# Weights of edges spread over the partitions: one 12-row load and a selector, or four 3-row loads and four row tiles

## The chip, the cores and the metric

The kernel runs on one core of a Trainium2 chip. The metric is the device time of one launch in microseconds, over three runs. A separate execution was recorded by the hardware profiler; all rows below come from that one.

## What is computed

A graph network over 50000 nodes and 50000 edges with 128 features: first a message-passing layer with an update and a layer norm, then three graph-attention layers with four heads and a last layer norm. The change touches only how the attention weights meet the features:

```python
e = leaky_relu(alpha_s[src] + alpha_d[dst], 0.2)
m = segment_max(e, dst); ex = exp(e - m[dst])
alpha = ex / segment_sum(ex, dst)[dst]            # (edges, 4 heads)
msg = alpha[:, :, None] * h[src]                  # weight times features
out = segment_sum(msg, dst).mean(axis=1) + b      # then y + y @ skip_W + skip_b, relu
```

## The kernel before

Edges are sorted by destination and cut into 98 blocks of 512 edges. Features lie on the 128 partitions and edges along the free axis. Each attention layer runs three phases one after the other: `gather_sources` (rows of the sources, differences between source and destination features), `attention_weights` (softmax weights for all edges) and `weigh_nodes` (the weighted sums).

`attention_weights` leaves each weight as three bf16 pieces that add up to its f32 value, in a DRAM table with 12 rows a block: row 3h + n is piece n of head h. `weigh_nodes` must multiply 128 partitions of f32 differences with one weight for each edge and head, so it has to spread a row over the 128 partitions. It does that on TensorE: a product of `pieces` (12 x 512) with `sel[:, h, :]`, a 12 x 128 matrix that is 1 in the three rows of head h and 0 elsewhere, puts the sum of the three pieces of head h on all partitions of a PSUM bank of that head (`p_wide[h]`, line 2171). `sel` is made once in `make_constants` with a memset, two affine selections on GpSimd (lines 109 to 132) and a cast on VectorE (line 139).

All order is written by hand: each engine runs `sweep`, which calls its `step(j, slot)` for the blocks in turn (8 peeled blocks, a hardware loop with four blocks a turn, and the rest), with four ring slots for what is loaded. In `weigh_nodes` the steps are:

- SyncE (`load`, lines 2108 to 2127) loads two blocks ahead: pieces, difference, ends_t and goes of a block, each after a wait that its ring slot is free; in the last layer also firsts (line 2137).
- TensorE, step j: the four products of block j (each waits until VectorE has read that head's bank of block j - 1, the semaphore `scaled`); then `heads` of block j - 1: one f32 product of `ends_t` with `minus_w` (line 2183) and four with the scaled heads (line 2186), all into `p_sum`; then `turn` of block j - 2, the transposition of the new features (line 2202, in the last layer 2200). An f32 product is two records in the trace.
- VectorE, step j, layers 0 and 1: a copy of row indices `sidx` for block j - 2 (line 2260), which first waits until the row stores of block j - 4 have landed; the mask `ends_next` of block j - 2 (line 2262); four multiplications `scaled` of block j (line 2270), each after its product; the segmented scan `sums_t` of block j - 1 (line 2291), after its `p_sum`. In layer 2 there are, in addition, the totals (line 2279), moments and normalisation of earlier blocks.
- ScalarE, step j: bias and ReLU `new_t` of block j - 1 (line 2221, after the scan), then in layers 0 and 1 the copies out of `p_rows` of block j - 2 (lines 2229, 2231) and the store of `ends_next`.
- GpSimd, step j: four indirect stores of 128 rows of block j - 2 (line 2155), after those copies and after `sidx`.

Of the kernel before, what the change touches and what calls it, by code (L numbers as in the profile page):

```python
# [21 lines left out]
ALU = mybir.AluOpType  # L22
# [6 lines left out]
P = 128  # L29
# [4 lines left out]
HEADS = 4  # L34
# [13 lines left out]
SLOPE = 0.2  # L48
RW = D + 2 * HEADS
PIECES = 3  # L50


@contextmanager
# [37 lines left out]
def make_constants(nc, s):  # L91

    with phase(nc, "const", "filled", "made") as (block, q):
        @block.gpsimd
        def _(pool):
            nc.gpsimd.memset(s.ident[:, :], 0.0).then_inc(q.filled, 1)
            nc.gpsimd.memset(s.lower[:, :], 1.0).then_inc(q.filled, 1)
            nc.gpsimd.memset(s.upper[:, :], 1.0).then_inc(q.filled, 1)
            nc.gpsimd.memset(s.upper_in[:, :], 1.0).then_inc(q.filled, 1)
            nc.gpsimd.memset(s.lower_in[:, :], 1.0).then_inc(q.filled, 1)  # L100
            nc.gpsimd.memset(s.ones[:, :], 1.0).then_inc(q.filled, 1)
            nc.gpsimd.memset(s.eps[:, :], EPS)
            nc.gpsimd.iota(s.iota256[:, :], [[1, 256]], base=0, channel_multiplier=0,
                           allow_small_or_imprecise_dtypes=True).then_inc(q.filled, 1)
            nc.gpsimd.iota(s.iota_t[:, :], [[1, T]], base=0, channel_multiplier=0,
                           allow_small_or_imprecise_dtypes=True).then_inc(q.filled, 1)
            nc.gpsimd.iota(s.dummy[:, :], [[0, 1]], base=SIDE, channel_multiplier=1,
                           allow_small_or_imprecise_dtypes=True).then_inc(q.filled, 1)
            nc.gpsimd.memset(s.sel_f[:, :, :], 1.0).then_inc(q.filled, 1)
            pool.wait_ge(q.filled, 10)  # L110

            nc.gpsimd.affine_select(out=s.ident[:, :], in_=s.ident[:, :], compare_op=ALU.not_equal, fill=1.0,
                                    base=0, pattern=[[-1, P]], channel_multiplier=1).then_inc(q.made, 1)

            nc.gpsimd.affine_select(out=s.lower[:, :], in_=s.lower[:, :], compare_op=ALU.is_gt, fill=0.0,
                                    base=0, pattern=[[-1, P]], channel_multiplier=1).then_inc(q.made, 1)

            nc.gpsimd.affine_select(out=s.upper[:, :], in_=s.upper[:, :], compare_op=ALU.is_gt, fill=0.0,
                                    base=0, pattern=[[1, P]], channel_multiplier=-1).then_inc(q.made, 1)

            nc.gpsimd.affine_select(out=s.upper_in[:, :], in_=s.upper_in[:, :], compare_op=ALU.is_ge, fill=0.0,
                                    base=0, pattern=[[1, P]], channel_multiplier=-1).then_inc(q.made, 1)

            nc.gpsimd.affine_select(out=s.lower_in[:, :], in_=s.lower_in[:, :], compare_op=ALU.is_ge, fill=0.0,
                                    base=0, pattern=[[-1, P]], channel_multiplier=1).then_inc(q.made, 1)

            nc.gpsimd.affine_select(out=s.sel_f[:, :, :], in_=s.sel_f[:, :, :], compare_op=ALU.is_ge, fill=0.0,
                                    base=0, pattern=[[-PIECES, HEADS], [0, P]], channel_multiplier=1
                                    ).then_inc(q.made, 1)
            pool.wait_ge(q.made, 6)  # L130

            nc.gpsimd.affine_select(out=s.sel_f[:, :, :], in_=s.sel_f[:, :, :], compare_op=ALU.is_ge, fill=0.0,
                                    base=PIECES - 1, pattern=[[PIECES, HEADS], [0, P]], channel_multiplier=-1
                                    ).then_inc(q.made, 1)

        @block.vector
        def _(dve):
            dve.wait_ge(q.made, 7)
            nc.vector.tensor_copy(s.sel[:, :, :], s.sel_f[:, :, :])
            nc.vector.tensor_copy(s.upper_b[:, :], s.upper[:, :])  # L140
            nc.vector.tensor_copy(s.lower_in_b[:, :], s.lower_in[:, :])
            nc.vector.tensor_copy(s.ones_b[:, :], s.ones[:, :])
            nc.vector.tensor_copy(s.iota256_b[:, :], s.iota256[:, :])
# [1914 lines left out]
def weigh_nodes(nc, s, layer, differences, nodes_t, nodes_t_next, goes_table, pieces_table, slot_rows, table):  # L2058
# [7 lines left out]
    with ExitStack() as ctx:  # L2066
# [3 lines left out]
        def pb(name, shape):  # L2070
            return ctx.enter_context(nc.psum_tensor(f"{name}_n{layer}", shape, F32))

        pieces = sb("pieces", [PIECES * HEADS, RING, BLOCK], BF16)
        difference = sb("difference", [P, RING, BLOCK])
        ends_t = sb("ends_t", [P, RING, BLOCK])
        goes = sb("goes", [P, RING, BLOCK + 1], BF16)
# [18 lines left out]
        with phase(nc, f"weigh{layer}", "pieces_a", "pieces_b", "pieces_c", "pieces_d", "diff_a", "diff_b", "diff_c",  # L2095
# [12 lines left out]
            def _(sp):  # L2108
                def load(j, slot):
                    if begun(j - RING):  # L2110
                        sp.wait_ge(q.widened, HEADS * (j - RING + 1))
                        hold(sp, q.passed)
                    sp.dma_start(pieces[:, slot, :], pieces_table[bass.ds(j * PIECES * HEADS, PIECES * HEADS), :]
                                 ).then_inc(pieces_loaded[slot], 16)
                    if begun(j - RING):
                        sp.wait_ge(q.scaled, HEADS * (j - RING + 1))
                        hold(sp, q.passed)
                    sp.dma_start(difference[:, slot, :], block_rows(differences, j)).then_inc(diff_loaded[slot], 16)
                    if begun(j - RING):
                        sp.wait_ge(q.headed, j - RING + 1)  # L2120
                        hold(sp, q.passed)
                    sp.dma_start(ends_t[:, slot, :], block_rows(nodes_t, j)).then_inc(nodes_loaded[slot], 16)
                    if begun(j - RING):
                        sp.wait_ge(q.scanned if last else q.masked, j - RING + 1)
                        hold(sp, q.passed)
                    sp.dma_start(goes[:, slot, :], row_of(goes_table[bass.ds(BLOCK * j, BLOCK + 1)]
                                                          ).to_broadcast([P, BLOCK + 1])
                                 ).then_inc(goes_loaded[slot], 16)
# [35 lines left out]
            def _(pe):  # L2164
                def step(j, slot):
                    if live(j):
                        landed(pe, pieces_loaded, j, slot, 1)
                        for h in range(HEADS):
                            if begun(j - 1):
                                pe.wait_ge(q.scaled, HEADS * (j - 1) + h + 1)  # L2170
                            nc.tensor.matmul(p_wide[h][:, :], s.sel[:, h, :], pieces[:, slot, :], start=True, stop=True  # L2171
                                             ).then_inc(q.widened, 1)
                    if live(j - 1):
                        heads(j - 1, (slot - 1) % RING)
                    if live(j - 2):
# [122 lines left out]
def build(nc, x, src, dst, w, out):  # L2298
# [17 lines left out]
    with ExitStack() as ctx:  # L2316
# [14 lines left out]
        s.lower_in_b = sb("lower_in_b", [P, P], BF16)  # L2331
        s.ones_b = sb("ones_b", [P, P], BF16)
        s.iota256_b = sb("iota256_b", [P, 256], BF16)
        s.sel_f = sb("sel_f", [PIECES * HEADS, HEADS, P])
        s.sel = sb("sel", [PIECES * HEADS, HEADS, P], BF16)
        s.disorder = sb("disorder", [1, 1], I32)
        s.pairs = sb("pairs", [P, T, 2], I32)
        s.source = sb("source", [P, T])
# [97 lines left out]
```

## Time and profile before

| | us |
|---|---|
| median of 3 runs | 8046.36 |
| lowest, highest | 8045.18, 8051.36 |
| the profiled execution's own time | 8075.63 |
| its span, first to last instruction | 8074.0 |
| weigh_nodes of layer 0, 1, 2 (stretches of the trace) | 704, 700, 685 |
| TensorE, VectorE, GpSimd busy in the whole span | 5448.4, 4030.7, 4861.7 |
| mean granted TensorE clock | 0.849 of full speed |

The profiled execution is 29.3 us above the median, so sums over the trace are made against 8075.63 and then moved by that amount. Busy time of an engine is the union of its instructions; what an engine waited for, and what released it, stands in the views of waits and in the timelines, in which a bracket at a row's end gives the idle time before it and its releaser.

### The profile page before, as it was taken

To read this page: it belongs to the slowest core of one execution; us is meant where nothing else is said; L and a number is where in the kernel's file an instruction comes from. 1 tells how busy PE (TensorE), PEld (TensorE's weight loads), DVE (VectorE), ACT (ScalarE), POOL (GpSimd) and SP (SyncE) were. 2 spreads that over 40 slices of the span, in tenths; PEclk is the share of its full clock that TensorE was granted. 3 is DMA by queue.
4 is the path that set the end of the run, shared out by engine and by line. 5 is a ranking of instruction groups with operands and counts; after the bars stand their busy time and mean duration, and the time that the engine had idled before them with its cause. 6 is when DMAs were issued, how large, how long until landed. Compare 5 with 4: busy or idle time off the path is not lost. (4 is left out here: it accounts for less than half of the span.)

```text
span 8074.0 us, 105335 instructions
## 1 busy us (share of the span) xinstructions
PE 5448.4 (67%) x20613; PEld 3143.9 (39%) x20613; DVE 4030.7 (50%) x11639; ACT 1918.3 (24%) x4441; POOL 4861.7 (60%) x4632
## 2 busy tenths in 40 slices
PE   0355555555588888866637997773999666654887
PEld 0233333333355555544423443442444323221333
DVE  1344444444222222234466664446666455558998
ACT  0122222222244444422211222331222222221111
POOL 0477777777577777766634556772555544432555
PEclk9677777778799999988878998886999777777999
DMA  7433333333233333349954455883455566643554
GB/s 293 48 59 59 59 59 59 59 60 60 72 110 106 105 102 103 101 148 296 294 168 130 155 162 174 269 276 100 145 157 163 171 193 194 195 145 88 152 161 136
DMA packets 797321, 1127.55 MB, mean 140 GB/s; under 512 B 179130, under 2 KB 418170, under 8 KB 794899
## 3 DMA queue, kind: packets, MB, share of 16 engines
q1 hardware_dynamic: 480409, 616.85, 25.4%
q0 software_dynamic: 189824, 275.36, 15.9%
q10 hardware_dynamic: 127008, 234.48, 7.6%
q8 instruction: 24, 0.39, 0.0%
q14 instruction: 56, 0.46, 0.0%
HBM read 665.08 MB, written 508.96 MB: 145 GB/s over the span
## 5 line engine op out<-in xcount | busy, mean ns | idle before, releaser
L1691 POOL DMA_INDIRECT src_rows_g<-x_rows,gidx_g x1176 | 1236.9, 1052 | 741.1 <-issue 323.3
L2155 POOL DMA_INDIRECT x_rows<-rows_n,sidx_n x784 | 781.9, 997 | 884.5 <-ACT node_scores L2231 561.4
L2186 PE MATMUL p_sum_n<-scaled_n,gat_f 128*128 128x512 f32 x2352 | 1080.3, 603 | 0.0
L2270 DVE TENSOR_TENSOR scaled_n<-difference_n,p_wide_n 128x512 f32<-128x512 f32 x1176 | 726.9, 679 | 36.6 <-DMA difference_n<-differences 35.9
L752 POOL DMA_INDIRECT sums_out<-rev_rows,ridx x392 | 636.2, 1623 | 161.1 <-issue 145.8
L2186 PEld LDWEIGHTS p_sum_n<-scaled_n,gat_f 128*128 128x128 f32 x2352 | 457.0, 194 | 583.0 <-issue 553.0
L2155 POOL DMA_INDIRECT out<-normal_n,sidx_n x392 | 381.3, 973 | 492.4 <-DVE normal_n L1137 395.9
L1728 PE MATMUL p_alone_g<-alone_in_g,mean_w 128*128 128x512 f32 x588 | 420.0, 804 | 217.7 <-ACT alone_g L1770 171.8
L831 PE MATMUL hid<-w_edge,x_t 128*128 128x256 f32 x1568 | 519.2, 464 | 0.0
L741 POOL DMA_INDIRECT x_src<-in_x,gidx x392 | 392.4, 1001 | 182.3 <-issue 118.6
L2221 ACT ACTIVATE new_t_n<-sums_t_n,bias_cols 128x512 f32<-128x512 f32 x294 | 212.1, 722 | 1216.9 <-DVE sums_t_n L2291 1216.9
L922 DVE TENSOR_TENSOR hidden<-hid,b_edge 128x256 f32<-128x256 f32 x392 | 166.5, 425 | 666.3 <-PE hid L831 666.3
L822 PE MATMUL node_counts<-in_block,in_row 128*128 128x392 bf16 x392 | 149.0, 380 | 482.6 <-DVE in_block L911 481.8
L2171 PE MATMUL p_wide_n<-pieces_n,sel 12*128 12x512 bf16 x1176 | 349.6, 384 | 177.5 <-DMA pieces_n<-pieces_table 130.1
L1849 DVE TENSOR_TENSOR difference_g<-dst_t_g,p_src_g 128x512 f32<-128x512 f32 x294 | 202.2, 688 | 526.2 <-PE p_src_g L1715 288.6
L1285 POOL DMA_INDIRECT ins<-sums_in,in_places x392 | 378.8, 966 | 135.0 <-issue 118.5
L1164 POOL DMA_INDIRECT slot_rows<-new_rows,places x392 | 385.6, 984 | 121.9 <-issue 117.3
L1770 ACT ACTIVATE alone_g<-p_alone_g,bias_cols 128x512 f32<-128x512 f32 x588 | 374.4, 682 | 330.7 <-PE p_alone_g L1728 173.0
L741 POOL DMA_INDIRECT x_dst<-in_x,gidx x392 | 377.8, 964 | 119.4 <-issue 116.7
L1728 PE MATMUL p_alone_g<-alone_g,mean_w 128*128 128x512 f32 x588 | 404.1, 811 | 2.3 <-ACT alone_g L1770 2.3
L812 PE MATMUL turned<-ident,x_src 128*128 128x128 f32 x392 | 143.2, 365 | 376.2 <-DVE src L901 374.1
L1437 DVE TENSOR_TENSOR total_rows<-base_rows,p_new 128x512 f32<-128x512 f32 x98 | 67.3, 687 | 641.3 <-PE p_new L1343 641.3
(324 smaller groups left out, 11007.0 us busy)
## 6 DMA issues: line engine op xcount, KB each, us to landing
alone_in_g<-x_first_t SPq DMA_DIRECT2D x294, 256.0 KB
differences<-difference_g ACTq DMA_DIRECT2D x294, 256.0 KB
difference_n<-differences SPq DMA_DIRECT2D x294, 256.0 KB
ends_t_n<-nodes_t SPq DMA_DIRECT2D x294, 256.0 KB, 3.2
x_rows<-alone_rows_g ACTq DMA_DIRECT2D x196, 272.0 KB
nodes_t<-ends_next_n ACTq DMA_DIRECT2D x196, 256.0 KB
ends_t_g<-nodes_t SPq DMA_DIRECT2D x196, 256.0 KB
goes_g<-goes_table SPq DMA_DIRECT2D x294, 128.2 KB
```

The lines of the kernel that those rows point to most:

```text
L741: pool.indirect_dma_start(to[:, half, k, :], None, x[:, :], bass.IndirectOffsetOnAxis(ap=gidx[:, half, k, j:j + 1], axis=0)).then_inc(gath ...
L752: pool.indirect_dma_start(sums_out[:, :], bass.IndirectOffsetOnAxis(ap=ridx[:, half, k:k + 1], axis=0), rev_rows[:, half, k, :], None, com ...
L831: mm = nc.tensor.matmul(hid[b][:, 0, 0:2 * D], x_t[:, b, j, :], s.w_edge[:, j, :], start=j == 0, stop=j == 1)
L1164: pool.indirect_dma_start(slot_rows[:, :], bass.IndirectOffsetOnAxis(ap=places[:, slot, c:c + 1], axis=0), new[:, slot, c, :], None, bound ...
L1285: pool.indirect_dma_start(ins[:, slot, c, :], None, sums_in[:, :], bass.IndirectOffsetOnAxis(ap=in_places[:, slot, c:c + 1], axis=0)).then ...
L1691: pool.indirect_dma_start(rows[:, slot, c, :], None, x_rows[:, :], bass.IndirectOffsetOnAxis(ap=gidx[:, slot, c:c + 1], axis=0)).then_inc( ...
L1728: nc.tensor.matmul(p_alone[k][:, :], s.mean_w[:, k, :], alone_t[k - 1][:, place % 2, :] if k else alone_in[:, place, :], start=True, stop=True
L1770: nc.scalar.activation(alone_t[k][:, place, :], p_alone[k][:, :], ACT.Identity if k == LAYERS - 1 else ACT.Relu, bias=s.bias_cols[:, k:k + ...
L2155: pool.indirect_dma_start(table[:, :], bass.IndirectOffsetOnAxis(ap=sidx[:, slot, c:c + 1], axis=0), normal[:, slot, c, :] if last else ro ...
L2171: nc.tensor.matmul(p_wide[h][:, :], s.sel[:, h, :], pieces[:, slot, :], start=True, stop=True).then_inc(q.widened, 1)
L2186: mm = nc.tensor.matmul(p_sum[place][:, :], s.gat_f[:, layer, h * D:(h + 1) * D], scaled[:, place, h, :], start=False, stop=h == HEADS - 1)
L2270: v.tensor_tensor(scaled[:, slot, h, :], difference[:, ring, :], p_wide[h][:, :], ALU.mult).then_inc(q.scaled, 1)
```

## The change

`pieces` becomes a tile of 128 partitions, of which the three rows of head h lie at partitions 32h to 32h + 2. SyncE loads them with one DMA for each head. The product of head h takes its moving operand from those three partitions, its weights from the same three partitions of the matrix of ones `ones_b`, and runs on the row tile of the array that begins at row 32h. TensorE waits for four DMAs of a ring slot instead of one. `sel` and `sel_f` and the instructions that made them are gone.

```diff
+QUAD = 32
...
-            nc.gpsimd.memset(s.sel_f[:, :, :], 1.0).then_inc(q.filled, 1)
-            pool.wait_ge(q.filled, 10)
+            pool.wait_ge(q.filled, 9)
...
-            nc.gpsimd.affine_select(out=s.sel_f[:, :, :], in_=s.sel_f[:, :, :], compare_op=ALU.is_ge, fill=0.0,
-                                    base=0, pattern=[[-PIECES, HEADS], [0, P]], channel_multiplier=1
-                                    ).then_inc(q.made, 1)
-            pool.wait_ge(q.made, 6)
-
-            nc.gpsimd.affine_select(out=s.sel_f[:, :, :], in_=s.sel_f[:, :, :], compare_op=ALU.is_ge, fill=0.0,
-                                    base=PIECES - 1, pattern=[[PIECES, HEADS], [0, P]], channel_multiplier=-1
-                                    ).then_inc(q.made, 1)
-
         @block.vector
         def _(dve):
-            dve.wait_ge(q.made, 7)
-            nc.vector.tensor_copy(s.sel[:, :, :], s.sel_f[:, :, :])
+            dve.wait_ge(q.made, 5)
...
-        pieces = sb("pieces", [PIECES * HEADS, RING, BLOCK], BF16)
+        pieces = sb("pieces", [P, RING, BLOCK], BF16)
...
-                    sp.dma_start(pieces[:, slot, :], pieces_table[bass.ds(j * PIECES * HEADS, PIECES * HEADS), :]
-                                 ).then_inc(pieces_loaded[slot], 16)
+                    for h in range(HEADS):
+                        sp.dma_start(pieces[QUAD * h:QUAD * h + PIECES, slot, :],
+                                     pieces_table[bass.ds(j * PIECES * HEADS + h * PIECES, PIECES), :]
+                                     ).then_inc(pieces_loaded[slot], 16)
...
-                        landed(pe, pieces_loaded, j, slot, 1)
+                        landed(pe, pieces_loaded, j, slot, HEADS)
                         for h in range(HEADS):
                             if begun(j - 1):
                                 pe.wait_ge(q.scaled, HEADS * (j - 1) + h + 1)
-                            nc.tensor.matmul(p_wide[h][:, :], s.sel[:, h, :], pieces[:, slot, :], start=True, stop=True
-                                             ).then_inc(q.widened, 1)
+                            part = slice(QUAD * h, QUAD * h + PIECES)
+                            nc.tensor.matmul(p_wide[h][:, :], s.ones_b[part, :], pieces[part, slot, :], start=True,
+                                             stop=True, tile_position=(QUAD * h, 0)).then_inc(q.widened, 1)
```

SyncE's queue at the start of `weigh_nodes` of layer 0, before (ISA and DMA rows stand in the order of issue; line numbers are those of each kernel):

```order
L2107 UNCONDITIONAL_BRANCH
L2113 DMA pieces_n<-pieces_table 12x512
L2118 DMA difference_n<-differences 128x512
L2122 DMA ends_t_n<-nodes_t 128x512
L2126 DMA goes_n<-goes_table 128x513
L2113 DMA pieces_n<-pieces_table 12x512
```

The same place of the changed kernel:

```order
L2097 UNCONDITIONAL_BRANCH
L2104 DMA pieces_n<-pieces_table 3x512 x4
L2110 DMA difference_n<-differences 128x512
L2114 DMA ends_t_n<-nodes_t 128x512
L2118 DMA goes_n<-goes_table 128x513
L2104 DMA pieces_n<-pieces_table 3x512 x4
```

Between the first piece of one block and the difference of the same block stand four issues instead of one, in each block; the products on TensorE keep their places, four in a row ahead of those for `p_sum`.

GpSimd's queue in `make_constants`, before:

```order
L107 IOTA dummy_row 128x1
L109 MEMSET sel_f 12x512
L112 AFFINE_SELECT ident<-ident 128x128
L115 AFFINE_SELECT lower<-lower 128x128
L118 AFFINE_SELECT upper<-upper 128x128
L121 AFFINE_SELECT upper_in<-upper_in 128x128
L124 AFFINE_SELECT lower_in<-lower_in 128x128
L127 AFFINE_SELECT sel_f<-sel_f 12x512
L132 AFFINE_SELECT sel_f<-sel_f 12x512
L57 UNCONDITIONAL_BRANCH
```

And in the changed kernel:

```order
L108 IOTA dummy_row 128x1
L112 AFFINE_SELECT ident<-ident 128x128
L115 AFFINE_SELECT lower<-lower 128x128
L118 AFFINE_SELECT upper<-upper 128x128
L121 AFFINE_SELECT upper_in<-upper_in 128x128
L124 AFFINE_SELECT lower_in<-lower_in 128x128
L58 UNCONDITIONAL_BRANCH
```

Three instructions are gone, and the selection of `lower_in` is the last before VectorE's casts.

## Rows read from the trace of the kernel before

**Rows 1.** Busy by stretches, weigh_nodes of layers 0 and 2: length, PE, PEld, DVE, ACT, POOL; clock

```profile
4276.00:4980.00 704.00, 656.40 (x2156) 317.51 (x2155) 428.25 (x690) 141.81 (x490) 392.07 (x394) 0.97 0.48 151
...
7367.00:8052.00 685.00, 608.87 (x1762) 254.26 (x1761) 653.44 (x1935) 100.54 (x195) 369.65 (x380) 0.98 0.55 155
```

**Rows 2.** Line L2171: its loads and products (ns min/median/max); last row: who waited for it

```profile
L2171 PEld LDWEIGHTS p_wide_n<-pieces_n,sel x1176: 90/91/147, 4275.9 to 8036.1; 12*128 12x128 bf16 x196
L2171 PE MATMUL p_wide_n<-pieces_n,sel x1176: 374/374/629, 4275.9 to 8036.3; 12*128 12x512 bf16 x196
...
  DVE scaled_n L2270: 0.7, 1
```

**Rows 3.** Line L2186, the sums: the one row of who waited for it (us, times)

```profile
  DVE sums_t_n L2291: 23.9, 16
```

**Rows 4.** Waits of VectorE in layer 0, 4276 to 4980: us in total, times, longest

```profile
DVE sidx_n L2260 <- DMA x_rows<-rows_n,sidx_n: 246.6, 96, 4.2
...
DVE sums_t_n L2291 <- PE p_sum_n L2186: 7.5, 6, 4.8
```

**Rows 5.** Timeline of VectorE in layer 1: start us, us, instruction [idle before <-releaser]

```profile
6033.67 0.17 DVE L2260 COPY sidx_n<-slot_plan_sb 128x4 int32 x1 [2.27 <-DMA x_rows<-rows_n,sidx_n]
...
6034.43 2.47 DVE L2270 TENSOR_TENSOR scaled_n<-difference_n,p_wide_n 128x512 f32<-128x512 f32 x4
6036.82 1.27 DVE L2291 TENSOR_TENSOR_SCAN sums_t_n<-goes_n,sums_t_n,p_sum_n 128x512 f32<-128x512 bf16 x1
...
6047.45 0.17 DVE L2260 COPY sidx_n<-slot_plan_sb 128x4 int32 x1 [2.42 <-DMA x_rows<-rows_n,sidx_n]
```

**Rows 6.** Timeline of ScalarE in layer 1: the last copy of a block

```profile
6039.49 0.21 ACT L2231 COPY node_scores<-p_rows_n 128x16 f32 x1
```

**Rows 7.** Timeline of GpSimd in layer 1: the last of a block's four stores

```profile
6044.43 0.97 POOL L2155 DMA_INDIRECT x_rows<-rows_n,sidx_n  x1 [0.30 <-issue]
```

**Rows 8.** Timeline of TensorE in layer 1: last product, the heads' sum, the turn

```profile
6030.27 0.38 PE L2171 MATMUL p_wide_n<-pieces_n,sel 12*128 12x512 bf16 x1 [0.21 <-DVE scaled_n L2270]
...
6031.54 3.60 PE L2186 MATMUL p_sum_n<-scaled_n,gat_f 128*128 128x512 f32 x8
6034.98 1.09 PE L2202 MATMUL p_rows_n<-turn_att,new_t_n 128*128 128x136 f32 x8
```

**Rows 9.** Timelines of TensorE and, last row, VectorE in layer 2

```profile
7688.08 0.66 PE L2200 MATMUL p_rows_n<-ident,new_t_n 128*128 128x128 f32 x4 [0.80 <-DVE totals_n L2279]
7688.67 1.03 PE L2171 MATMUL p_wide_n<-pieces_n,sel 12*128 12x512 bf16 x4
...
7690.59 3.60 PE L2186 MATMUL p_sum_n<-scaled_n,gat_f 128*128 128x512 f32 x8
...
7696.38 1.28 DVE L2291 TENSOR_TENSOR_SCAN sums_t_n<-goes_n,sums_t_n,p_sum_n 128x512 f32<-128x512 bf16 x1
```

**Rows 10.** Timelines of SyncE and, last row, TensorE at the start of layer 0

```profile
4274.28 0.31 SPq L2113 DMA_DIRECT2D pieces_n<-pieces_table  x1
...
4275.98 0.40 SPq L2113 DMA_DIRECT2D pieces_n<-pieces_table  x1
...
4279.59 1.88 PE L2171 MATMUL p_wide_n<-pieces_n,sel 12*128 12x512 bf16 x4 [1.81 <-DVE scaled_n L2270]
```

**Rows 11.** Waits of SyncE in layer 0, 4276 to 4980: us in total, times, longest

```profile
SPq L84 <- DVE ends_next_n L2262: 419.1, 94, 6.0
```

**Rows 12.** Timeline of the constants: GpSimd's last shared selection, VectorE's cast of upper

```profile
4.42 0.28 POOL L124 TENSOR_SCALAR_AFFINE_SELECT lower_in<-lower_in 128x128 f32<-128x128 f32 x1
...
6.37 0.21 DVE L140 CAST upper_b<-upper 128x128 bf16<-128x128 f32 x1
```

**Rows 13.** Layer 1: a stretch as in rows 1; timelines of TensorE and VectorE there

```profile
5927.40:5930.70 3.30, 3.30 (x5) 1.51 (x5) 0.90 (x1) 1.45 (x5) 0.72 (x1) 0.50 0.87 266
...
5929.44 4.25 PE L2186 MATMUL p_sum_n<-scaled_n,gat_f 128*128 128x512 f32 x8
...
5933.93 1.27 DVE L2291 TENSOR_TENSOR_SCAN sums_t_n<-goes_n,sums_t_n,p_sum_n 128x512 f32<-128x512 bf16 x1
```

More of the change, by code:

```diff
@@ L2333, in build @@
         s.iota256_b = sb("iota256_b", [P, 256], BF16)
-        s.sel_f = sb("sel_f", [PIECES * HEADS, HEADS, P])
-        s.sel = sb("sel", [PIECES * HEADS, HEADS, P], BF16)
         s.disorder = sb("disorder", [1, 1], I32)
```

## The prediction

> **What bounds the kernel now.** The change works in three stages, weigh_nodes of layers 0, 1 and 2, each some 700 us for 98 blocks. I read first the table by stretches [rows 1]: TensorE is busy 656 of layer 0's 704 us at a granted clock of 0.97, VectorE 428, GpSimd 392; in layer 2 VectorE is busy 653 of 685. So TensorE looks like the bound of layers 0 and 1, and the spreading products, 374 ns each, 1176 in all [rows 2], look like a place to save. But busy time does not say who waits for whom. The view of line L2171 does: in the whole run VectorE waited for a spread product once, 0.7 us [rows 2]. The view of line L2186 adds 23.9 us in 16 cases in which it waited for the sums behind them [rows 3]. In layer 0's table of waits, VectorE waited 246.6 us over 96 blocks for row stores to land, and 7.5 us for TensorE, 4.8 of them in one wait [rows 4]. TensorE is busy, and hardly ever late.
>
> What sets a block's 6.9 us in layers 0 and 1 is a loop without TensorE, read from three timelines in layer 1. The copy of indices (sidx, L2260) waits until the stores of two blocks earlier have landed. It runs at 6033.67; the mask and then scaled (6034.43) follow, then the scan (6036.82, 1.27 us) [rows 5]; ScalarE's activation and its copies of the block before end at 6039.70 [rows 6]; GpSimd's four indirect stores, which wait for those copies, end at 6045.40 [rows 7]; the next sidx of the same buffer starts at 6047.45 [rows 5]. As a sum: 0.76 (sidx and mask) + 2.39 (scaled) + 1.27 (scan) + 1.61 (ScalarE) + 5.70 (GpSimd) + 2.05 (landing) = 13.78 us for two blocks, 6.89 for one.
>
> TensorE stands beside it [rows 8]. Its last product of a block waits for scaled (0.21 us before 6030.27), so it starts no earlier however fast the others are. The sum that follows ends at 6035.14, its scan starts at 6036.82: 1.68 us of slack. In layer 2 VectorE's own queue is the bound. There TensorE's turn waits 0.80 us for VectorE's totals, the four products take 1.03 us, the sum ends at 7694.19, and its scan starts at 7696.38: 2.2 us of slack [rows 9].
>
> **The products.** Back to back, four take 1.03 us, so one starts each (1.03 - 0.37) / 3 = 0.22 us. If the four run side by side, up to 0.66 us less of TensorE per block, 294 times: 194 us. In layers 0 and 1 much of it cannot even appear, as the fourth product stays tied to scaled; in all three stages it goes into slack, so I take **0**. The cover is the loop and VectorE's queue; with both gone, the 194 us would show.
>
> The weight load and the change of array tiling around the four appear in no row. At least 0, if loads run ahead as now; at most one bf16 load of 0.09 us [rows 2] and one whole product time of 0.37 us for waiting until the array is empty, about 0.5 us a block. I take 0.3, between the two, since both sides of the four products are touched. It lies on the path from scaled through the fourth product and the sum to the scan, where 1.68 us is free: cost 0 too, with 1.4 us of slack left.
>
> The Trainium skill (TensorEngine Tiling (Array Packing), Key Properties) says that changing the tiling mode drains TensorE, and this change makes two such switches a block. By that rule the 0.3 is real and its low end is not; the sum stays the same, and no row of before shows a drain.
>
> **The loads.** SyncE issues four DMAs of three partitions instead of one of twelve. An issue takes 0.31 to 0.40 us [rows 10], with its address step some 0.45. That is 3 x 0.45 = 1.35 us more of SyncE's queue in a block, ahead of the issues for difference, ends_t, goes and, in layer 2, firsts, and whoever waits for these is VectorE or TensorE two blocks later. SyncE waits 419.1 us of layer 0 for the mask [rows 11], 4.3 us a block: it absorbs 1.35. The bytes and the rows of 1 KB stay. What three more completions do to the landing of the stores is not in the trace; from below 0, from above the difference between two neighbouring waits for landing, 2.27 and 2.42 us [rows 5], 0.15 us for 98 turns of the loop in two layers, 15 us. I take 0, since by the code's shapes the four small DMAs carry 12 KB beside 640 KB of other loads.
>
> At a stage's start nothing absorbs it. The pieces of block 1 are issued 1.70 us after those of block 0, and TensorE's first sum stands behind their products, which take 1.88 us at 4279.59 [rows 10]. Six more issues lie ahead of their last piece, 6 x 0.42 = 2.5 us; the large loads ahead of it shift by half as much. So the products of block 1 start 1.3 to 2.5 us later, but side by side they shrink from 1.88 to about 0.7, and those of block 2 give back 0.6 before the loop forms. Net -0.5 to +0.7 us a stage, 0.1 taken, in three stages: **+0.3**.
>
> **The constants.** Without sel, GpSimd drops a memset and two selections, and VectorE's casts wait only for lower_in. That selection ends at 4.70; the cast of upper started at 6.37 [rows 12] and could start at about 4.75, 1.6 us earlier, and the memset that goes too brings that to about 2: **-2**. The zeroing that follows waits for this phase. From above 0, if the transfers behind swallow it.
>
> **The clock.** The granted clock is 0.97 and 0.98 of 2.4 GHz in these stages [rows 1]. One stretch at 0.50 (1.2 GHz) is in the rows, from 5927.40; the sum then took 4.25 us, ended at 5933.69, and its scan started at 5933.93: 0.24 us was left [rows 13]. With 0.3 us more on that path such an event holds the scan by 0.06 us, with 0.5 us by 0.26. TensorE will also pause more, so such stretches will be more frequent. I take 12 more in each of layers 0 and 1 at 0.2 us: **+5**; ends 0 (the scan is never held) and 40.
>
> **Sum**: 0.3 - 2 + 5 = +3 us on the profiled execution's own 8075.6 us (span 8074.0), so 8079. That execution lies 29.3 us above the median of the runs, 8046.4; the time to expect is 8049.
>
> **Rivals.**
> (a) *TensorE is the bound and the products run side by side*: 194 us less, 7852. For it: 656 of 704 us busy. Against it: VectorE waited for TensorE 23.9 + 0.7 us in the whole run; if all of that vanished, with the constants' 2 us, the time would be 8020. Chance of over 16 us faster: 5%. TensorE: Matmul & The Clock Gate (Part 3) of the Trainium skill gives a speedup of 3.07 for four row tiles of 512 columns. As an estimate by that figure four products would take 0.29 us, and the saving would still fall into slack.
> (b) *The lower clock turns the slack into a wait*, the other side. TensorE's pause in a block of layers 0 and 1 grows, and it falls to 1.2 GHz in many of them. At that rate the sum's path takes 1.4 us longer (what 1.68 us of slack shrank to 0.24), against the 1.4 us left, and the scan, which lies on the loop, is held 0.1 to 0.5 us each time. It decides once a third of the 196 blocks is hit, 65 x 0.25 = 16 us; all of them at 0.4 give 78 us, 8124. Chance 13%.
> (c) *The change does not do what it says*: the four do not overlap and each exposes its load, 4 x (0.37 + 0.09) = 1.9 us instead of 0.9. TensorE's block is now 1.92 (products and minus_w, rows at 7688.67 and 7690.59) + 3.44 (the sum, 6031.54 to 6034.98) + 1.09 (the turn), about 6.4 us [rows 8, 9], and would be 7.4, 0.5 above the loop: 98 us in two layers, and in layer 2 some 35 us more: about 8180. For it: no row shows two products at once. Chance 5%.
> (d) The forecast, that slack takes it all: 77%.
>
> **How the numbers follow.** A measurement of this kernel can tell 0.2%, 16 us. Within that lies (d): 0.77. Faster is (a), 0.05; slower are (b) and (c), 0.18. The range goes down to 8034, the clock's term at 0, the starts at -1.5, and 9 of the 24 us of waits for TensorE gone, and up to 8074, the clock's term at 30 instead of 5. That leaves out (a), (c) and the upper half of (b).
>
> **What would show it.** Right: scaled still starts each 6.9 us; sidx waits for stores within 15 us of 246.6 in layer 0; in layer 2 the turn waits longer for totals, 1.1 to 1.4 us instead of 0.8; the casts start 2 us earlier. Wrong: the scans wait for TensorE's sums more than 20 us in a stage, scaled waits for the products at all in mid-stage, the sidx waits shrink together with the stage, or the granted clock falls under 0.9 while the stage grows.

## The result and the profile after

The changed kernel is slower: median 8076.2 us against 8052.1 us (16 runs of each), ratio 1.0028 with a 95% interval of 1.0015 to 1.0042. The forecast was 8049 with a range up to 8074. It started from the 8046.4 us of three runs of the kernel before; sixteen runs put that kernel at 8052.1. The change costs 24 us where the forecast had 3, and the range reached 28 us above its base, so the time lies outside it only by what the base moved. Single executions spread widely, 8026 to 8072 before and 8050 to 8098 after, so a difference of 20 us needs a dozen runs, and one profile shows the mechanism rather than the size.

The four products do run side by side where nothing holds them apart. This is TensorE's timeline in layer 2 of the changed kernel, to be set beside [rows 9]:

```profile
7707.42 0.66 PE L2193 MATMUL p_rows_n<-ident,new_t_n 128*128 128x128 f32 x4 [1.43 <-DVE totals_n L2272]
7708.02 0.39 PE L2164 MATMUL p_wide_n<-pieces_n,ones_b 3*128 3x512 bf16 x4
7708.34 1.12 PE L2176 MATMUL p_sum_n<-ends_t_n,minus_w 128*128 128x512 f32 x2
7709.30 3.60 PE L2179 MATMUL p_sum_n<-scaled_n,gat_f 128*128 128x512 f32 x8
```

All four take 0.39 us where they took 1.03, and the next product starts 0.32 us after the first of them (0.96 before). From the start of the last of the four to the start of the next product it is 0.305 us before and 0.315 us after (medians of 291 blocks), and from the turn's last record to the first of the four it is 0.21 us on both sides in these blocks. So emptying the array or an exposed weight load adds at most 0.01 us. TensorE then waits longer for VectorE's totals, 1.43 us instead of 0.80: in layer 2 the whole saving is a longer pause.

In layers 0 and 1 each product waits until VectorE has read its bank, and all four start within 0.02 us of each other in only 25 and 26 of 97 blocks (75 in layer 2). This is a block of layer 0 of the changed kernel:

```profile
4615.00 0.38 PE L2164 MATMUL p_wide_n<-pieces_n,ones_b 3*128 3x512 bf16 x1
...
4616.79 0.39 PE L2164 MATMUL p_wide_n<-pieces_n,ones_b 3*128 3x512 bf16 x1 [0.21 <-DVE scaled_n L2263]
```

The mean time from the first of the four to the next product fell there only from 1.39 us to 1.26 and 1.21.

VectorE's waits in layers 0 and 1 (us in total, times, longest), beside [rows 4]; the first three rows are layer 0, the others layer 1:

```profile
DVE sidx_n L2253 <- DMA x_rows<-rows_n,sidx_n: 241.5, 92, 5.6
DVE sums_t_n L2284 <- PE p_sum_n L2179: 19.6, 11, 4.8
...
DVE ends_next_n L2255 <- ACT new_t_n L2214: 6.9, 14, 0.7
...
DVE sidx_n L2253 <- DMA x_rows<-rows_n,sidx_n: 237.2, 90, 5.6
DVE sums_t_n L2284 <- PE p_sum_n L2179: 23.5, 15, 3.9
...
DVE ends_next_n L2255 <- ACT new_t_n L2214: 6.4, 11, 0.8
```

The loop over the stores is still the largest wait, but the scan's waits for TensorE's sums grew from 7.5 to 19.6 us in layer 0. For the whole run they grew from 23.9 [rows 3] to 49.1 us in 28 cases:

```profile
  DVE sums_t_n L2284: 49.1, 28
```

From the first to the last of the scaled in a stage this execution took 687.9, 691.8 and 670.0 us, against 673.6, 676.6 and 673.3 before: 14 and 15 us longer in layers 0 and 1, 3 us shorter in layer 2.

The loop of two blocks can be cut into its links, as the prediction does. These are means over blocks 6 to 93 of a stage, in us:

| | sidx to scaled | scaled to scan | scan to first store | four stores | landing | two blocks |
|---|---|---|---|---|---|---|
| before, layer 0 | 0.70 | 2.41 | 3.70 | 4.97 | 2.12 | 13.90 |
| change, layer 0 | 0.77 | 2.55 | 3.72 | 4.96 | 2.20 | 14.20 |
| before, layer 1 | 0.70 | 2.41 | 3.69 | 4.96 | 2.16 | 13.92 |
| change, layer 1 | 0.77 | 2.62 | 3.71 | 4.97 | 2.24 | 14.31 |

About half of the growth of 0.30 and 0.39 us lies between scaled and scan, where the scan waits for TensorE; the landing of the stores adds 0.08 us, and the stretch with the mask, which waits for ScalarE, 0.07.

One of the held scans, with the stretch by windows (as [rows 1]; the clock is the third figure from the right) and the timelines of TensorE and VectorE:

```profile
4632.90:4636.10 3.20, 3.20 (x5) 1.34 (x4) 2.91 (x5) 0.99 (x5) 1.01 (x2) 0.50 0.72 254
...
4632.41 5.29 PE L2179 MATMUL p_sum_n<-scaled_n,gat_f 128*128 128x512 f32 x8
...
4633.81 2.47 DVE L2263 TENSOR_TENSOR scaled_n<-difference_n,p_wide_n 128x512 f32<-128x512 f32 x4
4637.75 1.28 DVE L2284 TENSOR_TENSOR_SCAN sums_t_n<-goes_n,sums_t_n,p_sum_n 128x512 f32<-128x512 bf16 x1 [1.47 <-PE p_sum_n L2179]
```

The sum took 5.29 us instead of 3.60, with the clock at 1.2 GHz in part of it, and the scan was held 1.47 us. In [rows 13] the same event left 0.24 us over. The trace's granted clock shows 13 such falls in layer 0 and 17 in layer 1, against 4 and 6 before (counted from 10 us into a stage).

The constants went as forecast. VectorE's casts begin at 4.27; that of upper began at 6.37 [rows 12]:

```profile
4.27 0.23 DVE L130 CAST upper_b<-upper 128x128 bf16<-128x128 f32 x1 [4.27 <-POOL lower_in L124]
```

### The profile page after: what moved, and what is told of

It is laid out like the page before. It is cut to its first block and busy times, and to the rows that moved or that the text cites. A ratio compares the mean times of both kernels' runs of the same rounds, so it can differ in the third digit from the quotient of the medians.

```text
span 8093.2 us, 107788 instructions
## 1 busy us (share of the span) xinstructions
PE 5390.3 (67%) x20613; PEld 3133.8 (39%) x20613; DVE 4037.1 (50%) x11638; ACT 1919.0 (24%) x4441; POOL 4853.1 (60%) x4629
## 5 line engine op out<-in xcount | busy, mean ns | idle before, releaser
L2179 PE MATMUL p_sum_n<-scaled_n,gat_f 128*128 128x512 f32 x2352 | 1115.2, 619 | 0.0
L2164 PE MATMUL p_wide_n<-pieces_n,ones_b 3*128 3x512 bf16 x1176 | 245.6, 390 | 221.2 <-DMA pieces_n<-pieces_table 137.6
L2284 DVE TENSOR_TENSOR_SCAN sums_t_n<-goes_n,sums_t_n,p_sum_n 128x512 f32<-128x512 bf16 x291 | 370.3, 1272 | 36.6 <-PE p_sum_n L2179 35.7
```

Of the source, the lines that this page charges most:

```text
L2179: mm = nc.tensor.matmul(p_sum[place][:, :], s.gat_f[:, layer, h * D:(h + 1) * D], scaled[:, place, h, :], start=False, stop=h == HEADS - 1)
L2284: v.tensor_tensor_scan(sums_t[:, place, :], goes[:, (ring - 1) % RING, 0:BLOCK], p_sum[place][:, :], sums_t[:, 1 - place, BLOCK - 1:BLOCK] ...
```

## The experiments

Two theories stood at the start. *Clock*: TensorE pauses more, falls to 1.2 GHz more often, and each fall holds the scan. *Loads*: the three additional issues delay something that the loop waits for. Later a third was added, a rhythm of the loop in which a fall costs more. Ratios are against the kernel before, run on the same chips, and can differ a little from the quotient of the medians. Where e12 to e14 ran, the kernel before took 8066.3 us, so a median is compared only with the one beside it.

| run | edit | median us, runs | before there, runs | ratio, 95% |
|---|---|---|---|---|
| the change | | 8076.2, 16 | 8052.1, 16 | 1.0028 (1.0015 to 1.0042) |
| e1 | before + four loads | 8072.9, 12 | 8052.8, 35 | 1.0025 (1.0011 to 1.0038) |
| e2 | change + 6 fillers | 8058.3, 12 | 8052.8, 35 | 1.0003 (0.9989 to 1.0017) |
| e3 | change + 3 fillers | 8067.0, 12 | 8052.8, 35 | 1.0012 (0.9995 to 1.0028) |
| e4 | before + 3 fillers | 8056.5, 12 | 8052.8, 35 | 0.9999 (0.9989 to 1.0010) |
| e5 | before + eight loads | 8088.9, 6 | 8054.4, 17 | 1.0043 (1.0027 to 1.0058) |
| e6 | change, pieces issued late | 8075.4, 12 | 8054.4, 17 | 1.0019 (1.0004 to 1.0033) |
| e7 | change, two blocks a load | 8104.5, 6 | 8054.4, 17 | 1.0062 (1.0042 to 1.0082) |
| e8 | change + ring of four | 7815.6, 5 | 8054.4, 17 | 0.9701 (0.9688 to 0.9713) |
| e9 | before + ring of four | 7941.4, 4 | 8053.0, 15 | 0.9866 (0.9851 to 0.9881) |
| e10 | e9 + four loads | 7945.6, 4 | 8053.0, 15 | 0.9864 (0.9849 to 0.9879) |
| e11 | e1 + 3 fillers | 8063.4, 11 | 8053.0, 15 | 1.0017 (1.0005 to 1.0030) |
| e12 | before, short products | 8069.1, 12 | 8066.3, 29 | 1.0004 (0.9989 to 1.0019) |
| e13 | e6 + 6 fillers | 8074.6, 11 | 8066.3, 29 | 1.0006 (0.9993 to 1.0020) |
| e14 | before + four loads, late | 8087.4, 12 | 8066.3, 29 | 1.0022 (1.0008 to 1.0036) |

**e1, four loads alone.**

```diff
-                    sp.dma_start(pieces[:, slot, :], pieces_table[bass.ds(j * PIECES * HEADS, PIECES * HEADS), :]
-                                 ).then_inc(pieces_loaded[slot], 16)
+                    for h in range(HEADS):
+                        sp.dma_start(pieces[PIECES * h:PIECES * h + PIECES, slot, :],
+                                     pieces_table[bass.ds(j * PIECES * HEADS + h * PIECES, PIECES), :]
+                                     ).then_inc(pieces_loaded[slot], 16)
...
-                        landed(pe, pieces_loaded, j, slot, 1)
+                        landed(pe, pieces_loaded, j, slot, HEADS)
```

> The kernel before with one edit: the twelve rows of pieces come in four DMAs of three rows (to partitions 3h), TensorE waits for all four; products, sel and constants as before. Clock theory (the changed kernel lost its 24 us because TensorE pauses more in layers 0 and 1, falls to 1.2 GHz in 13 and 17 stretches instead of 4 and 6, and then holds the scan): no change, ratio 1.000 within 0.0015, scan's waits for the sums 7 to 9 us a stage, scaled to scaled 6.94 us a block. Load theory (three more issues and completions a block delay loads or the landing of the row stores that the loop waits for): ratio 1.002 to 1.003, 7.1 us a block in layers 0 and 1, with the scan's waits still under 9 us.

1.0025: the loads alone cost about what the change costs, and the clock theory's forecast of no change fell. The profiled execution took 8051.3 us, the shortest of its twelve, and its stages took 675.9 and 677.2 us, so they do not show the 20 us. It does show something new, in VectorE's timeline in layer 0:

```profile
4602.73 2.47 DVE L2272 TENSOR_TENSOR scaled_n<-difference_n,p_wide_n 128x512 f32<-128x512 f32 x4
...
4610.35 0.25 DVE L2262 COPY sidx_n<-slot_plan_sb 128x4 int32 x1 [3.74 <-DMA x_rows<-rows_n,sidx_n]
...
4611.11 2.47 DVE L2272 TENSOR_TENSOR scaled_n<-difference_n,p_wide_n 128x512 f32<-128x512 f32 x4
...
4615.39 0.17 DVE L2262 COPY sidx_n<-slot_plan_sb 128x4 int32 x1 [0.62 <-DMA x_rows<-rows_n,sidx_n]
...
4616.17 2.47 DVE L2272 TENSOR_TENSOR scaled_n<-difference_n,p_wide_n 128x512 f32<-128x512 f32 x4
```

Scaled starts 8.4 and then 5.1 us apart, where before 84 and 85 of a stage's 97 intervals lay between 6.1 and 7.7. Intervals under 5.6 us number 35 and 32 in its two stages, 2 and 3 before, and 21 and 16 in the changed kernel. The waits for the stores alternate, 3.74 and 0.62 us. In the short half VectorE comes straight from one block to the next and TensorE's slack is gone: the lower tenth of the slack between a sum's end and its scan, outside falls, is 0.05 us here and 1.0 before. Its stages had 5 and 7 falls to 1.2 GHz, hardly more than before, but in layer 0 all five held the scan by 1.47 us or more; before, four held it by 0.15 to 0.43. The landing of the stores is not longer here: its mean is 1.98 us in layer 0, against 2.12 before. In SyncE's timelines the issue of difference follows the first one of pieces by 1.86 us instead of 0.59; why that brings the uneven rhythm, no run shows.

**e2 and e3, filler products in the change.** With n = 6 and n = 3, in layers 0 and 1:

```diff
+                    if live(j) and begun(j - 1) and not last:
+                        if begun(j - 3):
+                            pe.wait_ge(q.scanned, j - 2)
+                        for _ in range(n):
+                            nc.tensor.matmul(p_sum[(slot - 1) % 2][:, 0:256], s.ones_b[:, :], s.iota256_b[:, :],
+                                             start=True, stop=True)
                     if live(j):
                         landed(pe, pieces_loaded, j, slot, HEADS)
```

> The changed kernel with six products of 256 bf16 columns (ones_b by iota256_b, some 0.64 us at 2.4 GHz) ahead of the four spreading products of each block in layers 0 and 1, into the bank of p_sum that the next sum starts afresh; layer 2 as in the change. TensorE does about as much as before the change and more than the changed kernel. Clock theory: stretches at 1.2 GHz fall from 13 and 17 to at most 6 a stage, the scan's waits fall from some 20 us to under 10, 6.95 us a block, the time is that of the kernel before, ratio 0.998 to 1.001. Load theory, or a cost of switching the tiling: more work on TensorE cannot help, ratio 1.003 or above.

> As the six-product filler, with three products (0.32 us). Clock theory: between the two, ratio 1.000 to 1.002, 5 to 10 stretches at 1.2 GHz a stage. Load theory: as the change, 1.003.

With six fillers the changed kernel became faster, though TensorE had more to do: 1.0003, whose interval only just meets the change's. With three, 1.0012 points the same way, but is not told apart from the change. With six, the falls went to 0 and 2, the scan's waits to 5.6 and 10.1 us, close to what the clock theory said, and the stages took 674.5 and 676.6 us, as before the change. The short intervals stayed (36 and 42), so the rhythm alone is not the cost.

**e4, fillers in the kernel before** (the same edit, n = 3).

> The kernel before with three filler products (0.32 us) ahead of the spreading products in layers 0 and 1; TensorE's block is 6.4 + 0.3 = 6.7 us against the loop's 6.9. Clock theory: its 4 and 6 stretches at 1.2 GHz shrink towards 0 to 3, the scan waits a few us less, ratio 0.998 to 1.000. If instead TensorE's own time had been close to the bound: ratio above 1.002, the scan waits more than 10 us a stage.

0.9999 (0.9989 to 1.0010), with 1 and 2 falls: in its even rhythm the kernel before loses nothing to the clock that this measurement can tell.

**e5, eight loads** (each of the four cut into two halves of the columns; TensorE waits for all eight).

```diff
+                    for h in range(2 * HEADS):
+                        cols = slice(BLOCK // 2 * (h % 2), BLOCK // 2 * (h % 2 + 1))
+                        sp.dma_start(pieces[PIECES * (h // 2):PIECES * (h // 2) + PIECES, slot, cols],
+                                     pieces_table[bass.ds(j * PIECES * HEADS + (h // 2) * PIECES, PIECES), cols]
+                                     ).then_inc(pieces_loaded[slot], 16)
```

> The kernel before with the pieces of a block in eight DMAs (three rows of 256 columns each) instead of one: seven extra issues, 3.2 us of SyncE's queue, against three and 1.35 us in the four-load kernel that measured 1.0025. Load theory (what the extra issues do to the big loads behind them, or their completions to the stores' landing, costs in proportion): 1.004 to 1.007, landing of the stores clearly above 2.1 us. Theory that the four loads cost nothing in steady state and only the clock does: 0.999 to 1.002. A cost of chance (which of two rhythms the loop falls into) would give 1.001 to 1.004 without order.

1.0043, 34 us: more loads, more cost. The short intervals number 44 and 38, the falls 13 and 11, the scan's waits 28 and 25 us. This kernel's TensorE has exactly the work of before, so falls to 1.2 GHz come with the rhythm too, not only with less work. The landing is no longer than before (means 2.04 and 2.08 us); the loop grew by 0.22 and 0.23 us between scaled and scan and by 0.18 and 0.16 between sidx and scaled. The load theory had expected a landing clearly above 2.1 us, so its price came true and its path did not.

**e6, pieces issued late.** The wait and the four issues of pieces moved behind difference and ends_t, ahead of the wait for the mask:

```diff
-                    for h in range(HEADS):
-                        sp.dma_start(pieces[QUAD * h:QUAD * h + PIECES, slot, :],
...
                     sp.dma_start(ends_t[:, slot, :], block_rows(nodes_t, j)).then_inc(nodes_loaded[slot], 16)
+                    for h in range(HEADS):
+                        sp.dma_start(pieces[QUAD * h:QUAD * h + PIECES, slot, :],
```

> The changed kernel with the four issues of pieces moved behind difference and ends_t of the same block, ahead of SyncE's wait for the mask, where the queue idles; so difference and ends_t are issued as early after the mask as before the change. Load theory by position (large loads issued 1.3 us later meet the row stores that the loop waits for): 1.000 to 1.0015, landing back at 2.1 us. Clock theory: as the change, 1.002 to 1.004, 12 or more stretches at 1.2 GHz a stage. Completion theory (each DMA's completion costs wherever it stands): as the change.

1.0019, not told apart from the change. The uneven rhythm is gone (2 short intervals a stage) and with it the falls (5 and 4), but the landing of the stores is longer: from the end of a block's fourth store to the sidx that waits for it the median is 2.34 and 2.33 us, against 2.08 and 2.10 before.

**e7, one load for two blocks.**

```diff
+                    if slot % 2 == 0:
...
+                        for h in range(HEADS):
+                            sp.dma_start(pieces[QUAD * h:QUAD * h + PIECES, slot:slot + 2, :],
+                                         by_block[h][:, bass.ds(j, 2), :]).then_inc(pieces_loaded[slot // 2], 16)
```

> The changed kernel with the pieces of two blocks in each DMA: four issues for two blocks, so one extra issue per block instead of three. Load theory: two thirds of the loads' 20 us come back, 1.001 or below. Clock theory: as the change, 1.002 to 1.004.

1.0062, the slowest, against both theories: fewer issues, a higher cost. The landing grew to 2.68 and 2.75 us, which is most of the growth of the loop (13.90 to 14.62 us in layer 0). So the number of issues alone does not set the cost. The edit also doubles each transfer and lets SyncE wait for one more block's products before it issues; which of these lengthens the landing was not isolated.

**e8, the change without the loop.** Rows and sidx in layers 0 and 1 get four buffers and four semaphores:

```diff
-        rows = sb("rows", [P, 2, 4, RW])
-        sidx = sb("sidx", [P, 2, 4], I32)
+        rows = sb("rows", [P, 2 if last else 4, 4, RW])
+        sidx = sb("sidx", [P, 2 if last else 4, 4], I32)
...
+                        kept = (ring - 2) % keep
+                        if begun(n - keep):
+                            dve.wait_ge(stored[kept], 64 // keep * (n - kept))
                         if begun(n - 2):
-                            dve.wait_ge(stored[place], 32 * (n - place))
```

> The changed kernel with four instead of two buffers for rows and sidx in layers 0 and 1, so that the copy of indices waits for the stores of four blocks earlier. If the loop through the stores is what bounds layers 0 and 1: its waits for landing go (under 20 us a stage), GpSimd's and TensorE's own queues are next (5.1 and 5.74 us a block), a block falls from 7.1 to 5.8 to 6.1 us, and the kernel gains 2 x 98 x 1.0 = 200 us, ratio 0.970 to 0.980, with the clock near 1.0 there since TensorE no longer pauses. If something else bounds them (DMA bandwidth): above 0.99.

0.9701. The wait for the stores is gone from VectorE's table in layer 0, and TensorE is the bound, at full clock (last row, columns as [rows 1]):

```profile
DVE ends_next_n L2259 <- ACT new_t_n L2215: 67.7, 96, 0.9
DVE sums_t_n L2288 <- PE p_sum_n L2180: 56.1, 95, 4.2
...
4290.00:4830.00 540.00, 540.00 (x2069) 281.38 (x2068) 421.49 (x658) 136.28 (x472) 365.42 (x376) 1.00 0.61 187
```

TensorE's timeline shows a block of 4610.56 - 4604.81 = 5.75 us:

```profile
4604.81 0.40 PE L2165 MATMUL p_wide_n<-pieces_n,ones_b 3*128 3x512 bf16 x4
4605.14 1.12 PE L2177 MATMUL p_sum_n<-ends_t_n,minus_w 128*128 128x512 f32 x2
4606.10 3.60 PE L2180 MATMUL p_sum_n<-scaled_n,gat_f 128*128 128x512 f32 x8
4609.53 1.09 PE L2196 MATMUL p_rows_n<-turn_att,new_t_n 128*128 128x136 f32 x8
4610.56 0.40 PE L2165 MATMUL p_wide_n<-pieces_n,ones_b 3*128 3x512 bf16 x4
```

**e9 and e10, the same ring without the change, and with its four loads only.**

> The kernel before with four buffers for rows and sidx in layers 0 and 1 (the edit of the ring run, without the change). TensorE is then the bound: a block of 1.92 + 3.44 + 1.02 = 6.38 us, so 2 x 98 x (6.95 - 6.38) = 110 us less than before, ratio 0.985 to 0.988, and 0.64 us a block above the ring with the change, which took 5.74. If the products side by side are worth nothing even then: the same 0.970 as the ring with the change.

> The same ring of four with the four loads but the old products. If the loads cost only through the loop over the stores: the time of the ring before within 0.0007, 6.38 us a block. If issues or completions cost by themselves: 15 to 25 us more than the ring before, 6.45 us a block or above.

0.9866 and 0.9864. In e9 TensorE's block is 4607.26 - 4600.88 = 6.38 us:

```profile
4600.88 1.03 PE L2172 MATMUL p_wide_n<-pieces_n,sel 12*128 12x512 bf16 x4
...
4607.26 1.03 PE L2172 MATMUL p_wide_n<-pieces_n,sel 12*128 12x512 bf16 x4
```

Two things follow. Where TensorE is the bound, the change is worth 7941.4 - 7815.6 = 126 us, and 196 x 0.64 = 125 us accounts for it. And the loads cost nothing that can be told once no wait for the stores is on the path: e10 lies 4 us from e9, inside intervals of 12 us each way, and its stages took 621.4 and 621.0 us against 620.2 and 620.5.

**e11, four loads with three fillers.**

> The kernel before with four loads (1.0025 alone) and three filler products a block in layers 0 and 1, which took the stretches at 1.2 GHz down to one and two in the kernel before. If the loads cost by shifting the loop into a rhythm in which each stretch at 1.2 GHz holds the scan 1.5 us instead of 0.3: without such stretches the cost goes, 0.999 to 1.001. If they cost by later landings alone: 1.0025 as without the filler.

1.0017 (1.0005 to 1.0030), between the two expectations: not told apart from e1, but above no cost. Its layer 0 still had 6 falls and 18 us of waits for the sum, its layer 1 one fall and 10 us; the stages took 687.2 and 676.6 us. The layer that was nearly rid of its falls was as short as before, and the other was not; but e1's profiled execution, with 5 and 7 falls, was as short too, so single traces do not settle it.

**e12, less work on TensorE with one load.** It leaves out part of the weights of heads 0 to 2:

```diff
-                            nc.tensor.matmul(p_wide[h][:, :], s.sel[:, h, :], pieces[:, slot, :], start=True, stop=True
-                                             ).then_inc(q.widened, 1)
+                            n_cols = BLOCK if isinstance(j, int) or h == HEADS - 1 or last else P
+                            nc.tensor.matmul(p_wide[h][:, 0:n_cols], s.sel[:, h, :], pieces[:, slot, 0:n_cols], start=True,
+                                             stop=True).then_inc(q.widened, 1)
```

> The kernel before, one load, but in the hardware loop of layers 0 and 1 the products of heads 0 to 2 cover only the first 128 of 512 columns (the other weights are stale, so those messages are left unweighted by this block): TensorE has about 0.5 us less to do in a block, as in the change, its fourth product and the loads stay. If the clock costs by itself: 10 or more stretches at 1.2 GHz a stage and 1.001 to 1.003. If only the loads cost: 0.999 to 1.0005, however often the clock falls, since the scan keeps 0.2 us in such a stretch.

1.0004. The falls rose to 9 and 7, but VectorE's table for layer 0 has almost the waits of before:

```profile
DVE sidx_n L2261 <- DMA x_rows<-rows_n,sidx_n: 246.4, 95, 3.9
...
DVE sums_t_n L2292 <- PE p_sum_n L2187: 9.1, 7, 6.2
```

Less work on TensorE by itself, with the old load, has no cost that this measurement can tell; its interval reaches 1.0019, and the edit takes off 0.5 us a block, not 0.64.

**e13 and e14, both remedies in the change; four late loads with the old products.**

> The changed kernel with both remedies: pieces issued behind difference and ends_t, and six filler products. If the place of the issues and the clock are the two causes: 0.998 to 1.000, no stretches at 1.2 GHz in layers 0 and 1, even rhythm. If the later landing that the late pieces showed alone (2.4 us) stays: 1.001 to 1.002.

> The kernel before with four loads issued behind difference and ends_t, old products. If the place ahead of the large loads makes their cost: 0.999 to 1.001 and no rhythm of 5.1 and 8.4 us. If four issues cost anywhere: 1.0015 to 1.0025.

e13 gave 1.0006, e14 1.0022. The intervals do not tell them apart from each other. In e13 the falls are 1 and 1 and the rhythm is even, but the landing stays at 2.34 and 2.30 us and the stages took 679.8 and 680.8 us. e14 speaks against the idea that only the place ahead of the large loads matters: the rhythm is even and the falls are 3 and 5, but the landing is 2.36 and 2.38 us, the stages took 684.2 and 683.2 us, 17 us more than before in all, and the waits for the stores in layer 0 grew over [rows 4]:

```profile
DVE sidx_n L2262 <- DMA x_rows<-rows_n,sidx_n: 252.0, 94, 4.4
```

Such a landing, in GpSimd's and VectorE's timelines of e14, is 4611.47 - (4608.16 + 0.97) = 2.34 us:

```profile
4608.16 0.97 POOL L2157 DMA_INDIRECT x_rows<-rows_n,sidx_n  x1 [0.30 <-issue]
...
4611.47 0.17 DVE L2262 COPY sidx_n<-slot_plan_sb 128x4 int32 x1 [2.82 <-DMA x_rows<-rows_n,sidx_n]
```

## Why the prediction was wrong

The forecast that slack takes the saving held. The step that failed is the one that let the four loads cost 0 in steady state, and with it the price of a fall of the clock.

1. **TensorE is late for nobody, the loop over the stores sets the pace.** Right, and shown: without the loop (e8, e9) the two kernels fall by 239 and 112 us below the kernel before on their chips, and the change is then worth 126.
2. **The products run side by side, worth 0.** Right in layer 2: 1.03 to 0.39 us. The bound of 0.66 us a block was 0.64. In layers 0 and 1 they stay tied to scaled in three blocks of four, as the prediction had it for the fourth product. In layer 2 the turn's wait grew from 0.80 to 1.43 us, forecast 1.1 to 1.4.
3. **Switching costs 0.3 us a block.** Wrong in size, without effect: the next product starts 0.315 us after the last of the four, where it was 0.305. The Trainium skill says that changing the tiling mode drains TensorE (TensorEngine Tiling (Array Packing), Key Properties). In this trace at most 0.01 us of that shows. The Trainium skill also has a speedup of 3.07 for four row tiles of 512 columns (TensorE: Matmul & The Clock Gate, Part 3). The rows of layer 2 agree: 0.96 / 0.32 = 3.0.
4. **The loads cost nothing in steady state.** This is the step that failed. I had bounded the landing of the stores at 0 to 15 us and took 0 because the bytes are few. The four loads alone cost 20 us (e1), eight 34 us (e5), and none that can be told once the loop is cut (e10). The only path that I gave them was a longer landing, and in the changed kernel that path is small: 0.08 us a turn of the loop, 49 turns in each of two layers, 8 us, inside the 15 that I had allowed. What I left out is that the loads change the rhythm of the blocks: in intervals of 5.1 us TensorE's sum has no slack, and a fall of the clock then holds the scan.
5. **The clock's term, +5 us.** The mechanism (more falls, the scan held) was seen, and the count was near: 9 and 11 more falls, 12 forecast. But I priced each at the slack of an even rhythm, 0.2 us; in the change, 19 of the 30 falls held the scan by 1.47 us or more. In the profiled execution the scan's waits grew by 12 and 15 us, and a turn of the two-block loop meets every second of them; layer 1's 23.5 us passed the mark of 20 that was to show the prediction wrong. Rival (b) had this path, with many falls at 0.25 us instead of some 30 at 1.5. With one load, shorter work shows no cost (e12), so the price seems to need both.
6. **The constants, -2 us.** The cast of upper began 2.1 us earlier. Against a spread of 46 us between runs of one kernel the total cannot show it.

The upper end of the range rested on the clock's term alone. That the time came out only 2 us above it is luck as far as the loads are concerned.

What stays open is how the 24 us divide. Fillers bring the changed kernel to 1.0003 though its four loads remain, and the four loads without the change cost 1.0025; both sums cannot be read as independent terms, and the intervals are too wide to give shares. The traces show two ways of losing time: an uneven rhythm in which the scan is held (e5), and an even one in which the stores land later (e6, e7, e14). The changed kernel has mostly the first. Why the loads bring on either is not shown; that the large loads meet the last store in the DMA queues would be a guess.

## What to carry to other kernels

Find the loop that sets the pace, then ask of every edit what it does to each link of that loop, above all to the order and the time at which its parts meet: here one small load cut into four, with the same bytes, cost 20 us, by a changed rhythm or a later landing. A saving on a busy engine is worth nothing until the wait that really paces it is cut; here, with four buffers instead of two, which alone gave 0.9866, the change no longer lost 24 us but gained 126, and the two together gave 0.9701 (0.9688 to 0.9713). And price an event by the slack in the rhythm that the change makes, not in the old one.

## What was not expected of the hardware

- A loop of two interleaved chains with the same total can run rather evenly (6.1 to 7.7 us a block) or in pairs (5.1 and 8.4); three more small DMAs ahead of two large ones were enough to move it from one to the other (e1), and behind them they were not (e14).
- Adding six products a block, 0.75 us of TensorE's time (4602.33 to 4603.08 in e2's timeline), made a kernel faster by about 18 us (8076.2 to 8058.3); TensorE then fell from 2.4 to 1.2 GHz 0 and 2 times in the two stages, instead of 13 and 17.
- Going from the full array to row tiles and back within a block added 0.01 us at most (0.305 us before, 0.315 after, from the last spread product to the next).
- Runs of one kernel without any change differ by up to 0.6% (8026 to 8072 us). Some of that lies where no edit reaches: over the profiled executions, the stretch between the last scaled of layer 1 and the first of layer 2 took 1009 to 1048 us.
